# Audio tower on one core: clamp removed, causal mask moved from GpSimd to a TensorE product

## The chip, the cores and the metric

The kernel is written in Bass for one of the eight cores of a Trainium2 chip. A core has five engines that run their own instruction streams and meet at semaphores: TensorE (PE, matrix products; PEld is its load of the stationary operand), VectorE (DVE), ScalarE (ACT), GpSimd (POOL) and SyncE (SP, which here only issues DMAs). The metric is the device time of one launch, in microseconds. The kernel before takes 1479.08 us (median of three runs, 1477.64 to 1479.68).

## What is computed

Input: 32 clips of 80 mel bands and 750 frames. Four steps follow one another.

1. Tokens: windows of 8 frames, hop 4, times a 640 x 256 matrix, then a LayerNorm with gain and shift. 186 tokens of 256 features per clip, 5952 in all.
2. Attention: LayerNorm, q, k, v with 16 heads of 16 features, and in place of a softmax a squared softplus under a causal mask:

```
scores = jnp.einsum('bhqd,bhkd->bhqk', q, k) * hs ** (-0.5)
p = jax.nn.softplus(scores)
p = p * p
p = p * causal
attn = p / (jnp.sum(p, axis=-1, keepdims=True) + 1e-09)
```

   then attn times v, an output projection, and the residual sum.
3. LayerNorm, a router over 8 experts, top 2, and a table of at most 930 tokens per expert in order of arrival.
4. Each expert: 256 to 1024, ReLU, 1024 to 256, times the router weight, added to the tokens.

## The kernel before

The program has two stages. The first does steps 1 to 3, pair of clips by pair of clips (16 pairs, 372 tokens each); the second does step 4, expert by expert. The change touches the first stage only.

**Precision.** A product of two f32 operands is three products of halves: high x high, high x low, low x high. The halves are made by a rounding copy (ScalarE or VectorE, `..._hi`) and a subtraction (VectorE or GpSimd, `..._lo`, `x_lo`, `attn_lo`).

**Units.** Attention of one pair is cut into 12 units, numbered w = 0 to 11 by `unit(w)`: 2 groups of 8 heads, 2 clips, 3 parts. Parts 0 and 1 are 4 heads with keys 0 to 127 against all 186 queries (4 x 186 = 744 columns, in two banks of 372). Part 2 is all 8 heads with keys 128 to 185 against queries 128 to 185 (8 x 58 = 464 columns on 58 rows). Keys lie on partitions, queries on columns. A unit passes through:

- `scores` (TensorE, L1163, recorded at L1041): 3 products per bank, so 6 in parts 0 and 1, and 3 in part 2, into one of two score buffers (`s = 2 * (w % 2)`). It waits (L1166) until `soft` of unit w - 2 has read the buffer.
- `expo` (ScalarE, L658): Exp, with the factor 1/4 (SCALE) as scale, into a ring of four buffers `probs`.
- `clamp` (VectorE, L879): minimum with 2^60 in place, so that the logarithm stays finite.
- `loga` (ScalarE, L662): Ln(1 + e) in place. It waits for `clamp_done`.
- `soft` (VectorE, L889): the larger of that and the scaled score, which it reads from the score buffer. This gives softplus also where Exp was cut.
- `square` (ScalarE, L666).
- `causal` (GpSimd, L532): an affine_select that sets the entries with query < key to zero.
- `weigh` (TensorE, L1195 and L1202): squares times v, with a block of ones in v that makes the denominators. It waits for `causal_done`.

**Order.** No planner is at work. On each engine the instructions run strictly in the order written by `body(i, parity)`: for each w of pair i first the steps whose time falls on w, then the unit functions with a fixed lag, then the steps whose time falls on w + 0.5. VectorE does `soft` of unit w - 1 and then `clamp` of w; ScalarE `loga` of w - 1, `expo` of w, `square` of w - 2; GpSimd `causal` of w - 2; TensorE `weigh` of w - 3 and `scores` of w + 1. The steps are the other work of earlier and later pairs, at times relative to their pair's unit 0, in units. So while pair i is in attention, the tokens of later pairs are made (`tok_tiles`, `front_a` to `front_d`, `affine`, `x_hi`, `x_lo`), and the pairs before are projected, added and routed (`divide`, `scale_heads`, `project`, `residual`, `norm2`, `top_two`, `weights`, `ranks`, `places`, `lists`). Pairs 4 to 11 run in a hardware loop of two pairs per turn; the others are unrolled.

**Steps that the prediction speaks of.**
- `affine` on GpSimd: times gamma (L519), at w = 3.5, and plus beta (L514), at 4.5; `x_lo`: the low halves of the input, L505 at w = 6 and L507 at w = 6.5; `lists`: indirect DMAs that write the routing table (L547), at w = 2, 3 and 4; `attn_lo` (L540), at 7 and 8. In GpSimd's queue `causal` of units 0 to 4 stands between them.
- `front_c` on VectorE, at w = 5.5: mean and variance of the tokens, ending with `ve` (L812), for which ScalarE's `guess` waits in order; `front_d` at w = 7: L816, L817, L819 and the normalisation L824.
- The denominators: `weigh` of unit 11, `take_u` (ScalarE, to `u`), `move_den` (SP, four DMAs, L402), `divide` (VectorE at w = 3.5: `den_eps` L897, reciprocal L898), `move_rden` (L408), `spread_rden` (TensorE, L1099).
- `project` (TensorE at w = 9.5), `residual` (VectorE at w = 10.5, ending with L914, which is `h1_made`). SP's queue then holds, in order of issue: `keep_h0` (a copy of 372 KB to `h_kept`, L417, and, once that has landed, one to `h_next`, L422), `store_h1` (372 KB, L427), `store_tokens` (372 KB, L432, after `norm2`), `move_den`, `spread_q`, `move_rden`.

**Setup.** GpSimd makes constants (identity, tables), each counted in `pool_setup`. VectorE splits the weights: `split_rest` rounds the q and k weights (L780) and subtracts (L781); SP's later weight loads wait for that. At that time GpSimd clears `big` (L569).

Of the kernel before, what the change touches and what calls it, by code (L numbers as in the profile page):

```python
# [18 lines left out]
ALU = mybir.AluOpType  # L19
ACT = mybir.ActivationFunctionType  # L20
# [7 lines left out]
P = 128  # L28
EPS = 1e-5
DEN_EPS = 1e-9  # L30
LN_MAX = 2.0 ** 60
# [23 lines left out]
def audio_tower(nc, x, tok_w, biases, gamma, beta, wqk_t, wv_t, wp_t, wr_t, b_router, w_in, w_out,  # L55
# [39 lines left out]
    with ExitStack() as ctx:  # L95
# [24 lines left out]
        with ExitStack() as mem:  # L120
# [16 lines left out]
            ones_b = sb("ones_b", [P, T], BF16)  # L137
            expert_id = sb("expert_id", [P, E])
# [112 lines left out]
            clamp_done = sem("clamp_done")  # L251
# [3 lines left out]
            causal_done = sem("causal_done")  # L255
# [98 lines left out]
            def _(sp):  # L354
# [11 lines left out]
                def later_setup():  # L366
# [6 lines left out]
                    sp.wait_ge(pool_setup, 9)  # L373
# [98 lines left out]
            def _(pool):  # L472
                setup = [0]

                def made(ins, wait=False):
                    setup[0] += 1
                    ins.then_inc(pool_setup, 1)
                    if wait:
# [4 lines left out]
                made(pool.memset(before_f[:], 1.0))  # L483
                made(pool.memset(blank[:], 1 << 20), True)
# [7 lines left out]
                                        pattern=[[1, T]], channel_multiplier=-1))  # L492
                made(pool.iota(expert_id[:], pattern=[[1, E]], base=0, channel_multiplier=0,
# [26 lines left out]

                def causal(n, w):

                    ct, b, part = unit(w)
                    buf = probs[w % RING]
                    wait_apart(pool, square_done, n * UNITS + w + 1, pool_passed)
                    if part < 2:
                        a = buf.rearrange("p (h q) -> p h q", h=4)[:, :, 0:K0]
                        pattern = [[0, 4], [1, K0]]
                    else:
                        a = buf[0:K1, 0:HT * K1].rearrange("p (h q) -> p h q", h=HT)  # L530
                        pattern = [[0, HT], [1, K1]]
                    pool.affine_select(out=a, in_=a, compare_op=ALU.is_ge, fill=0.0, base=0, pattern=pattern,  # L532
                                       channel_multiplier=-1).then_inc(causal_done, 1)
# [33 lines left out]
                def body(i, parity):  # L567
# [4 lines left out]
                    for w in range(UNITS):  # L572
                        do(steps, i, parity, w, 0)
                        n, u_ = behind(i, w, 2)
                        if here(n):
                            causal(n, u_)
                        do(steps, i, parity, w, 1)
# [5 lines left out]
            def _(act):  # L583
                act.preload_act_table_set("natural_log_exp_and_others")
                act.wait_ge(pool_setup, 11)
# [64 lines left out]
                def expo(n, w):  # L650
                    s = 2 * (w % 2)
# [6 lines left out]
                    act.activation(dst, src, ACT.Exp, scale=SCALE).then_inc(exp_done, 1)  # L658
# [936 lines left out]
```

## Time and profile before

One execution was profiled; it took 1474.86 us, its instructions span 1472.9 us, and TensorE's mean granted clock was 0.856 of full speed.

| engine | busy us | share of the span | instructions |
|---|---|---|---|
| TensorE, products | 1155.0 | 78% | 8304 |
| TensorE, weight loads | 983.9 | 67% | 8304 |
| VectorE | 865.3 | 59% | 2138 |
| ScalarE | 681.9 | 46% | 1250 |
| GpSimd | 637.8 | 43% | 564 |

The first stage fills about the first 1085 us, the experts the rest, in which TensorE is busy without a pause. Of the first stage, the 192 units cost 135.3 us of `expo`, 136.1 of `clamp`, 142.0 of `loga`, 158.2 of `soft`, 141.1 of `square` on their engines and 130.4 of `causal` on GpSimd.

How to read it: busy time of TensorE is modelled and includes the pipeline's latency, so the distance from start to start of neighbouring products says more than the duration of one. A wait is given with what ended it. "issue" means that the engine waited for nothing that the profile shows.

### The profile page before, as it was taken

The page shows a single profiled execution, that of the slowest core. Times are in us where ns is not written, and L with a number is a line of the kernel's source. Part 1 is how long each engine was busy: PE and PEld are TensorE (multiplying, and loading weights), DVE is VectorE, ACT ScalarE, POOL GpSimd, SP SyncE. Part 2 cuts the span into 40 slices and gives each one's busy share as a digit, 9 for nine tenths or more (in the row PEclk, how much of TensorE's full clock was granted, in tenths as well). Part 3 has the DMA queues.
Part 4 walks back from the last instruction along what each step waited for, and adds up shares of the span by engine and source line. Part 5 has one row for each costly group of instructions (what it writes and reads, how often), then busy time and mean ns, then how long its engine had stood idle before and what let it go on. Part 6 is the DMA issues. An engine that isn't in the chain of part 4 may idle for free. (4 is left out here: it accounts for less than half of the span.)

```text
span 1472.9 us, 24118 instructions
## 1 busy us (share of the span) xinstructions
PE 1155.0 (78%) x8304; PEld 983.9 (67%) x8304; DVE 865.3 (59%) x2138; ACT 681.9 (46%) x1250; POOL 637.8 (43%) x564
## 2 busy tenths in 40 slices
PE   2567977968778687777877869765409999999997
PEld 2555856747566475656756648644309999999997
DVE  7276576766667657668766767655415444454441
ACT  1265655555455556555655556554204322233320
POOL 5133235354343525435354353334363464554543
PEclk8678988879788888887978889777659999999999
DMA  3111112122121212212222122121221333333422
GB/s 108 42 45 52 49 48 55 49 59 52 46 54 43 63 49 44 56 42 47 57 50 60 42 44 47 29 54 33 79 72 18 91 92 58 71 97 94 106 27 27
DMA packets 71925, 82.78 MB, mean 56 GB/s; under 512 B 25785, under 2 KB 62018, under 8 KB 71836
## 3 DMA queue, kind: packets, MB, share of 16 engines
q1 hardware_dynamic: 54428, 68.84, 17.2%
q0 software_dynamic: 17408, 12.85, 7.0%
q8 instruction: 44, 0.72, 0.2%
q14 instruction: 45, 0.37, 0.1%
HBM read 39.09 MB, written 20.01 MB: 40 GB/s over the span
## 5 line engine op out<-in xcount | busy, mean ns | idle before, releaser
L1041 PE MATMUL score<-big,kh 128*128 128x372 f32 (+1 forms) x640 | 223.6, 437 | 160.1 <-DVE probs_all L889 151.7
L532 POOL TENSOR_SCALAR_AFFINE_SELECT probs_all<-probs_all 128x512 f32<-128x512 f32 (+1 forms) x192 | 130.4, 680 | 500.5 <-ACT probs_all L666 499.5
L1041 PEld LDWEIGHTS score<-big,kh 128*128 128x128 f32 x640 | 126.7, 229 | 212.8 <-DVE probs_all L889 180.6
L889 DVE SCALAR_TENSOR_TENSOR probs_all<-score,probs_all 128x744 f32<-128x744 f32 (+1 forms) x192 | 158.2, 824 | 81.6 <-ACT probs_all L662 59.6
L662 ACT ACTIVATE probs_all<-probs_all 128x744 f32<-128x744 f32 (+1 forms) x192 | 142.0, 739 | 97.3 <-DVE probs_all L879 94.9
L658 ACT ACTIVATE probs_all<-score 128x744 f32<-128x744 f32 (+1 forms) x192 | 135.3, 705 | 109.9 <-PE score L1041 109.5
L1352 POOL DMA_INDIRECT out<-y,lists x64 | 116.0, 1813 | 141.3 <-DVE y L1445 132.3
L547 POOL DMA_INDIRECT table<-entry,place_i x96 | 126.7, 1320 | 60.9 <-issue 34.7
L1396 ACT ACTIVATE hh<-inner 128x468 fp32r<-128x468 f32 x128 | 71.8, 561 | 172.3 <-PE inner L1497 172.3
L879 DVE TENSOR_SCALAR probs_all<-probs_all 128x744 f32<-128x744 f32 (+1 forms) x192 | 136.1, 709 | 24.4 <-ACT probs_all L658 24.3
L1511 PE MATMUL rows<-w2l,hh 128*117 128x256 f32 x512 | 143.7, 281 | 0.0
L666 ACT ACTIVATE probs_all<-probs_all 128x744 f32<-128x744 f32 (+1 forms) x192 | 141.1, 735 | 0.0
L1436 DVE SCALAR_TENSOR_TENSOR hl<-inner,hh 128x468 fp32r<-128x468 f32 x128 | 82.6, 645 | 87.6 <-ACT hh L1396 87.6
L1041 PE MATMUL score<-big,kl 128*128 128x372 f32 (+1 forms) x320 | 128.1, 400 | 0.0
L1511 PEld LDWEIGHTS rows<-w2l,hh 128*117 128x117 f32 x512 | 91.5, 179 | 0.0
L1445 DVE TENSOR_SCALAR y<-rows,lists 117x256 f32<-117x256 f32 x64 | 30.9, 483 | 101.4 <-PE rows L1511 92.0
L1342 POOL DMA_INDIRECT got<-tokens,lists x64 | 69.1, 1080 | 49.2 <-issue 39.0
L540 POOL TENSOR_TENSOR al<-u,ah 128x372 fp32r<-128x372 f32 x64 | 61.8, 975 | 55.3 <-ACT ah L682 55.3
L1099 PE MATMUL work<-rden,pick 128*128 128x372 f32 x128 | 66.2, 637 | 22.8 <-DVE topd L936 15.1
L1041 PE MATMUL work<-mel_wh,xa 128*124 128x256 f32 x288 | 81.7, 291 | 0.0
L1041 PE MATMUL work<-mel_wl,xa 128*124 128x256 f32 x288 | 79.4, 290 | 0.0
L1497 PE MATMUL inner<-gth,big 128*128 128x468 f32 x256 | 77.3, 381 | 0.0
(181 smaller groups left out, 3098.0 us busy)
## 6 DMA issues: line engine op xcount, KB each, us to landing
xraw<-in_x SPq DMA_DIRECT2D x16, 745.5 KB, 4.2
big<-q_hl SPq DMA_DIRECT2D x256, 46.5 KB, 2.1
probs_all<-in_w_in SPq DMA_DIRECT2D x8, 1024.0 KB, 5.0
xraw<-in_w_out SPq DMA_DIRECT2D x8, 1024.0 KB, 7.5
h_next<-h SPq DMA_DIRECT2D x16, 372.0 KB
h_kept<-h_next SPq DMA_DIRECT2D x16, 372.0 KB
out<-h SPq DMA_DIRECT2D x16, 372.0 KB
tokens<-xn SPq DMA_DIRECT2D x16, 372.0 KB
```

What stands on the lines that cost most here:

```text
L532: pool.affine_select(out=a, in_=a, compare_op=ALU.is_ge, fill=0.0, base=0, pattern=pattern, channel_multiplier=-1).then_inc(causal_done, 1)
L547: pool.indirect_dma_start(out=table_dram[:, :], out_offset=bass.IndirectOffsetOnAxis(ap=place_i[:T, c, k:k + 1], axis=0), in_=entry[:T, c, ...
L658: act.activation(dst, src, ACT.Exp, scale=SCALE).then_inc(exp_done, 1)
L662: act.activation(whole(w), whole(w), ACT.Ln, bias=1.0).then_inc(ln_done, 1)
L666: act.activation(whole(w), whole(w), ACT.Square).then_inc(square_done, 1)
L879: dve.tensor_scalar(whole(w), whole(w), LN_MAX, None, ALU.min).then_inc(clamp_done, 1)
L889: dve.scalar_tensor_tensor(out=a, in0=x_, scalar=SCALE, in1=a, op0=ALU.mult, op1=ALU.max).then_inc(max_done, 1)
L1041: last = pe.matmul(o, lhs, rhs, start=(t == 0), stop=(t == len(terms) - 1))
L1352: pool.indirect_dma_start(out=out[:, :], out_offset=bass.IndirectOffsetOnAxis(ap=lists_sb[b][:S, s, 0:1].bitcast(U32), axis=0), in_=y[:S, ...
L1436: dve.scalar_tensor_tensor(out=hl[a][:, t, :], in0=inner[t % 4][:, 0:HALF], scalar=0.0, in1=words(hh[a][:, t, :]), op0=ALU.max, op1=ALU.su ...
L1497: last = pe.matmul(inner[t % 4][:, 0:HALF], w_[b][:, c, t * P:t * P + P], g_[:, a, c, :], start=(k == 0), stop=(k == 3 * CT - 1))
L1511: last = pe.matmul(rows[s % 2][:S, 0:D], h_[:, t, at:at + S], w_[b][:, t, :], start=(k == 0), stop=(k == 3 * ITILES - 1))
```

## The change

The clamp goes: Exp may overflow to infinity, and `soft` caps the logarithm at 41 before it takes the larger of it and the score. `loga` waits for `exp_done` directly. The factor 1/4 moves into the q weights (a scaling of 512 columns in the setup), so that the score buffer holds scaled scores. The causal mask is added to the scores before Exp: each accumulation group of `scores` begins with a bf16 product of the identity (stationary) and a table that is 0 where query >= key and -1e30 elsewhere; the squares of such entries come out as 0. GpSimd's `causal` goes, and `weigh` waits for `square_done`. The setup makes the tables: a memset and an affine_select on GpSimd, eleven copies to bf16 on VectorE.

```diff
-                    act.activation(dst, src, ACT.Exp, scale=SCALE).then_inc(exp_done, 1)
+                    act.activation(dst, src, ACT.Exp).then_inc(exp_done, 1)
...
-                    act.wait_ge(clamp_done, n * UNITS + w + 1)
+                    act.wait_ge(exp_done, n * UNITS + w + 1)
...
+                dve.tensor_copy(ident_b[:], ident[:]).then_inc(dve_setup, 1)
+                for h in range(2):
+                    dve.tensor_copy(future_b[:, h, :], future_f[:]).then_inc(dve_setup, 1)
+                for h in range(HT):
+                    dve.tensor_copy(future_b1[:, h, :], future_f[:, 0:K1]).then_inc(dve_setup, 1)
...
+                    link(dve.tensor_scalar(sv[:, :, 0:D], sv[:, :, 0:D], SCALE, None, ALU.mult))
                     link(dve.tensor_copy(qk_wh[:], sv))
...
-                def clamp(n, w):
-
-                    dve.wait_ge(exp_done, n * UNITS + w + 1)
-                    dve.tensor_scalar(whole(w), whole(w), LN_MAX, None, ALU.min).then_inc(clamp_done, 1)
...
-                    dve.scalar_tensor_tensor(out=a, in0=x_, scalar=SCALE, in1=a, op0=ALU.mult,
+                    dve.scalar_tensor_tensor(out=a, in0=a, scalar=SOFT_CAP, in1=x_, op0=ALU.min,
                                              op1=ALU.max).then_inc(max_done, 1)
...
-                        if here(i):
-                            clamp(i, w)
...
-                        n, u_ = behind(i, w, 2)
-                        if here(n):
-                            causal(n, u_)
...
-                        last = products(o, [(kh[:, ct, a:a + P], rhs[0]), (kh[:, ct, a:a + P], rhs[1]),
+                        future = future_b if part < 2 else future_b1
+                        last = products(o, [(ident_b[:, :], future[:].rearrange("p h q -> p (h q)")),
+                                            (kh[:, ct, a:a + P], rhs[0]), (kh[:, ct, a:a + P], rhs[1]),
                                             (kl[:, ct, a:a + P], rhs[0])])
...
-                    wait_apart(pe, causal_done, n * UNITS + w + 1, pe_passed)
+                    wait_apart(pe, square_done, n * UNITS + w + 1, pe_passed)
```

## Rows read from the trace of the kernel before

**Rows 1.** Waits: engine, tile, line, releaser: total us, times, longest us.
```profile
PE score L1041 <- DVE probs_all L889: 151.7, 72, 10.5
...
DVE den_eps L897 <- DMA den<-u: 97.7, 15, 12.6
...
DVE probs_all L889 <- issue: 21.5, 3, 7.2
```

**Rows 2.** Stretches: us; busy us of PE, PEld, DVE, ACT, POOL; clock; DMA share.
```profile
591.57:618.95 27.38, 22.30 (x199) 19.37 (x199) 16.70 (x54) 17.09 (x34) 14.47 (x14) 0.98 0.29 64
618.95:621.70 2.75, 0.00 (x0) 0.00 (x1) 2.72 (x4) 0.00 (x0) 1.27 (x1) 0.50 0.37 72
621.70:635.57 13.87, 9.82 (x55) 5.91 (x56) 12.47 (x33) 7.91 (x15) 6.65 (x6) 0.75 0.18 57
635.57:652.54 16.97, 16.68 (x114) 14.50 (x114) 10.20 (x29) 10.04 (x18) 4.82 (x6) 0.72 0.13 23
```

**Rows 3.** Timeline of SP's DMA issues: start us, us, line, out<-in, count.
```profile
591.74 0.72 SPq L417 DMA_DIRECT2D h_kept<-h_next  x1
...
603.51 4.43 SPq L432 DMA_DIRECT2D tokens<-xn  x1
609.71 5.35 SPq L402 DMA_DIRECT2D den<-u  x4
```

**Rows 4.** Timeline of TensorE, 372-column f32 products in a row.
```profile
517.81 0.51 PE L1041 MATMUL work<-xth,qk_wh 128*128 128x372 f32 x1
518.12 0.51 PE L1041 MATMUL work<-xtl,qk_wh 128*128 128x372 f32 x1
...
519.45 0.33 PE L1041 MATMUL work<-xtl,qk_wh 128*128 128x372 f32 x1
519.62 0.33 PE L1041 MATMUL work<-xth,qk_wl 128*128 128x372 f32 x1
```

**Rows 5.** Timeline of TensorE, bf16 products of ranks and the next.
```profile
589.27 0.20 PE L1041 MATMUL work<-seen_b,ones_b 124*124 124x8 bf16 x1
589.33 0.36 PE L1041 MATMUL work<-bias_rows,one_rows 128*124 128x256 f32 x1
589.53 0.28 PE L1041 MATMUL work<-p_wh,ah 128*124 128x256 f32 x1
```

**Rows 6.** Groups by line and shape: the wide clamp (busy us, mean ns).
```profile
L879 DVE TENSOR_SCALAR probs_all<-probs_all 128x744 f32<-128x744 f32 x128 | 79.9, 624 | 24.4 <-ACT probs_all L658 24.3
```

**Rows 7.** Timeline of VectorE, stretches B and C.
```profile
618.95 1.34 DVE L897 TENSOR_SCALAR den_eps<-den 96x62 f32<-96x62 f32 x1 [6.52 <-DMA den<-u]
...
625.73 1.88 DVE L812 TENSOR_SCALAR ve<-mv 124x3 f32<-124x3 f32 x1
...
630.73 0.14 DVE L816 TENSOR_TENSOR rb<-ra 124x3 f32<-124x3 f32 x1
630.91 1.12 DVE L817 SCALAR_TENSOR_TENSOR rc<-rb,ve 124x3 f32<-124x3 f32 x1
```

**Rows 8.** Timeline of GpSimd, the same stretches.
```profile
618.43 1.80 POOL L514 TENSOR_TENSOR h<-h,bet 124x768 f32<-124x768 f32 x1
...
625.30 2.29 POOL L505 TENSOR_TENSOR xb<-xraw,xa 128x994 fp32r<-128x994 f32 x1
...
630.72 1.29 POOL L507 TENSOR_TENSOR xa<-xraw,xa 128x497 fp32r<-128x497 f32 x1
```

**Rows 9.** Timeline of VectorE, a clamp in another period.
```profile
438.17 4.94 DVE L879 TENSOR_SCALAR probs_all<-probs_all 58x464 f32<-58x464 f32 x1
```

**Rows 10.** Timeline of GpSimd at that clamp.
```profile
440.58 2.27 POOL L505 TENSOR_TENSOR xb<-xraw,xa 128x994 fp32r<-128x994 f32 x1
```

**Rows 11.** Timeline of VectorE in the setup.
```profile
14.87 11.51 DVE L780 CAST qk_wh<-probs_all 128x1024 fp32r<-128x1024 f32 x1
...
31.93 0.43 DVE L785 CAST v_wh<-probs_all 128x512 fp32r<-128x512 f32 x1 [4.29 <-DMA probs_all<-in_wp_t]
```

**Rows 12.** Timeline of GpSimd in the setup.
```profile
15.79 10.04 POOL L569 MEMSET big<- 128x11904 f32 x1
```

More of the change, by code:

```diff
@@ L30 @@
 DEN_EPS = 1e-9
-LN_MAX = 2.0 ** 60
+SOFT_CAP = 41.0
+FUTURE = -1e30
 def words(ap):
@@ L137, in audio_tower @@
             ones_b = sb("ones_b", [P, T], BF16)
+            ident_b = sb("ident_b", [P, P], BF16)
+            future_f = sb("future_f", [P, N])
+            future_b = sb("future_b", [P, 2, N], BF16)
+            future_b1 = sb("future_b1", [P, HT, K1], BF16)
             expert_id = sb("expert_id", [P, E])
@@ L250, in audio_tower @@
             exp_done = sem("exp_done")
-            clamp_done = sem("clamp_done")
             ln_done = sem("ln_done")
@@ L254, in audio_tower @@
             square_done = sem("square_done")
-            causal_done = sem("causal_done")
             pv_done = sem("pv_done")
@@ L372, in later_setup @@
                                  wp_t.rearrange("(c p) n -> p c n", p=P)).then_inc(w_loaded, 16)
-                    sp.wait_ge(pool_setup, 9)
+                    sp.wait_ge(pool_setup, 11)
                     sp.dma_start(table_dram.rearrange("(p n) w -> p (n w)", p=96).bitcast(I32),
@@ L483, in _ @@
                 made(pool.memset(before_f[:], 1.0))
+                made(pool.memset(future_f[:], 0.0))
                 made(pool.memset(blank[:], 1 << 20), True)
@@ L492, in _ @@
                                         pattern=[[1, T]], channel_multiplier=-1))
+                made(pool.affine_select(out=future_f[:], in_=future_f[:], compare_op=ALU.is_ge, fill=FUTURE, base=0,
+                                        pattern=[[1, N]], channel_multiplier=-1))
                 made(pool.iota(expert_id[:], pattern=[[1, E]], base=0, channel_multiplier=0,
@@ L519, in affine @@
                     pool.tensor_tensor(h0[:T], xn[:T], g, ALU.mult).then_inc(h0_scaled, 1)
[L521 to L533, printed above, removed]
                 def attn_lo(n, groups):
@@ L584, in _ @@
                 act.preload_act_table_set("natural_log_exp_and_others")
-                act.wait_ge(pool_setup, 11)
+                act.wait_ge(pool_setup, 13)
                 act.wait_ge(dve_setup, 2)
@@ L770, in _ @@
                 dve.memset(seen_b[:], 0.0).then_inc(dve_setup, 1)
-                dve.wait_ge(pool_setup, 9)
+                dve.wait_ge(pool_setup, 11)
                 dve.tensor_copy(before[:], before_f[:]).then_inc(dve_setup, 1)
-                SETUP = 11
+                dve.tensor_copy(ident_b[:], ident[:]).then_inc(dve_setup, 1)
[3 more added lines that the diff above has]
+                    dve.tensor_copy(future_b1[:, h, :], future_f[:, 0:K1]).then_inc(dve_setup, 1)
+                SETUP = 22
                 dve.wait_ge(dve_setup, SETUP)
@@ L1172, in scores @@
                         h = part * 4 + 2 * j
+                        if w == 0 and j == 0 and isinstance(n, int) and n == 0:
+                            pe.wait_ge(dve_setup, 22)
                         if part < 2:
@@ L1213, in project_and_rank @@
                     project(n, (2,))
-                pe.wait_ge(pool_setup, 11)
+                pe.wait_ge(pool_setup, 13)
                 steps = [
```

## The prediction

> **What bounds the kernel now.** I read four views in this order: the waits, busy time by stretch, SP's issues, and the timelines of single engines. The table above gives no engine more than 78%, so no engine is the bound everywhere. The waits [rows 1] show two: TensorE's first score product of a unit waits 151.7 us in total for VectorE's `soft` (L889), and VectorE waits 97.7 us in 15 times for the copy of the denominators. One wait is a queue in front of TensorE, the other a DMA in front of VectorE, and both come once per pair of clips.
>
> I then cut one period of the steady loop, 60.97 us, at four events [rows 2]: the end of `residual` (591.57), the start of `den_eps` (618.95), the first score product of unit 5 (621.70), that of unit 8 (635.57), and the next end of `residual` (652.54). The reader is to see four different limits:
> - A, 27.38 us: TensorE is busy 22.30. The end is set by SP's queue [rows 3]: the copy `h_kept` goes out right after `residual` (591.74), `tokens` is issued at 603.51 and the `den` copies at 609.71 behind it, and VectorE, which stands at `divide`, gets `den` at 618.95. Everything on this path moves bytes that were released by `residual`.
> - B, 2.75 us: VectorE alone (`den_eps`, reciprocal, `soft` of unit 3), which frees the score bank for unit 5.
> - C, 13.87 us: TensorE busy 9.82, VectorE 12.47. VectorE's queue is the limit and TensorE loses 4.05 us.
> - D, 16.97 us: TensorE busy 16.68. TensorE is the limit.
>
> So a saving counts in B, C and D only, and an added TensorE product counts in D and, once VectorE is no longer the limit, in C.
>
> **The change part by part, against the profiled execution's 1474.86 us.**
>
> *Mask products.* Two products per unit of 372 columns in parts 0 and 1, one of 464 columns in part 2: 20 per pair. The trace has no wide bf16 product. Neighbouring 372-column f32 products start 0.31 us apart where the clock is at its lower level (517.81 to 518.12) and 0.17 apart at the upper (519.45 to 519.62) [rows 4]; the narrow bf16 products of `ranks` start 0.06 apart, and the 256-column f32 product after them takes a slot of 0.20 [rows 5] where 0.17 x 256/372 makes 0.12, so 0.08 more for the change of type. Bounds per product: 0.06 from the narrow ones; 0.39 from 0.31 plus 0.08. I take the f32 spacing, 0.17 or 0.31 (464 columns: 0.21 or 0.39), because it has the same width; a mask cannot gain time.
>  In A stand units 11 and 0 to 4, ten products, 1.7 us at the upper level (its granted clock is 0.98 [rows 2]). They lie in TensorE's idle 5.1 us of A and 2.75 of B: cost nothing; without that cover 1.7. Six of them come before the heads of unit 11, so the `den` issue moves from 609.71 to some 610.7, still behind the bytes of `tokens` in the queue.
>  In C stand units 5, 6, 7: 0.39 + 0.62 + 0.34 = 1.35 (clock rising, 0.75 on average). In D units 8, 9, 10: 0.39 + 0.62 + 0.34 = 1.35, less the 0.1 or so that the 0.29 idle can hide: +1.3.
>
> *Clamp gone.* A wide clamp takes 0.62 us on average [rows 6]; three stand in C (units 4, 5, 6): 1.9. ScalarE's `loga` now follows its own `expo` and waits for no VectorE instruction, so the logarithm of unit 4 is ready before `soft` asks for it.
>
> *Causal gone from GpSimd.* Its own duration is not on a path in this period. What matters is that `affine` and `x_lo` stand behind it in GpSimd's queue. In C, `x_lo` (L505, 2.29 us from 625.30) [rows 8] starts late because of it and holds up VectorE's `ve` (L812), a 3-element instruction that takes 1.88 us [rows 7]; L507 (630.72) does the same to L817, 1.12 us. Their neighbour L816, of the same size, takes 0.14 [rows 7], so 1.7 + 0.95 = 2.65 us of VectorE's path in C are waiting for GpSimd. Without `causal`, the two `lists` and both `affine` steps come some 3 us earlier (two selects and the waits for their squares are gone): L514 at about 615.4, L505 right behind it, 617.2 to 619.5; L507 right after ScalarE's split, some 5 us earlier. Both then miss L812 and L817. Bounds of this gain: 0 (they land on other VectorE instructions) and 2.65; I take most of it.
>  C then is the larger of VectorE's 13.87 - 1.9 - 2.65 = 9.3 and TensorE's 9.82 + 1.35 = 11.2. What is late next is TensorE: C = 11.2, a gain of 2.7.
>  B: `den_eps` took 1.34 because L514 ran from 618.43 to 620.23 [rows 7, 8]. Now L505 runs there until some 619.5: `den_eps` ends near 619.7 and not 620.29. Bounds: -1.1 (nothing in its way) and +2.2 (a whole L505 ahead of it). I take -0.5.
>
> *Where this could be wrong by a rule.* A clamp was once stuck for 4.94 us, from 438.17 to 443.11 [rows 9], and left VectorE only when L505 (440.58, 2.27) [rows 10] had ended; before that L514 and a select had run back to back. So VectorE does not slip in between two GpSimd instructions that follow each other closely.
>  The Trainium skill, "SBUF — State Buffer", section "SBUF: two separate sides", states that the port pair shared by VectorE and GpSimd is an exclusive lock: who starts first holds it for the whole instruction, and the other is fully blocked. By that rule removing the selects is no plain gain, since it lets L514 and L505 run without a pause; the trace agrees with the lock in rows 9 and 10.
>
> *Setup.* VectorE has eleven small copies more and one scaling of 512 columns, ahead of the split of the weights. The split's cast (L780) took 11.51 us behind GpSimd's clearing of `big`, 10.04 us [rows 11, 12]; the new copies stand in line before it and wait in its place. Eleven at 0.2 (between the 0.14 of a tiny instruction [rows 7] and the 0.43 of a copy of 512 columns [rows 11]) and one of 0.43 make 2.7 us; bounds 0.4 (the copies slip in before the clearing) and 11 x 0.43 + 0.43 = 5.2. All later work waits for the split: +2.7.
>  `soft` with operands exchanged, `Exp` without scale, q's weights scaled once: 0, since the instructions keep their number, shape and memories.
>
> **The sum.** Per period 0 (A) - 0.5 (B) - 2.7 (C) + 1.3 (D) = -1.9. From the second pair to the last there are 14 periods: -27. In three of them VectorE stands still for some 7 us in A for no reason that the profile shows (L889, 21.5 us in 3 times [rows 1]) and that stall, not `den`, sets the end of A, so that some masks of A count: +1 each, +3. Setup +2.7. Tail and the expert stage: the latter has none of the changed instructions; in the tail I count 0. Together -21: 1454 for an execution like the profiled one. The median of the runs shown is 1479.08, 4.2 above the profiled; so **1458**.
>
> **Rivals.**
> - *The clock stays up.* For: the granted clock is 0.75 in C and 0.72 in D [rows 2], i.e. more than half of D at 1.2 GHz, after the stalls of C, which shrink. Against: the stall in A and B, after which it falls first, remains. If half of D's 9.5 us at the lower level went to the upper, 2.4 less per period: -33, 1425. Chance 0.15.
> - *Only the clamps come back.* The two waits for GpSimd in C remain in some other place. VectorE's path in C is 13.87 - 1.9 = 12.0, so C gains 1.9: 14 x (-0.5 - 1.9 + 1.3) + 5.7 = -10; with half of the 1.9 lost again to waits for TensorE +3. Middle -4: 1475. For: L505 must run somewhere near the start of C. Against: it is free to start before. Chance 0.14.
> - *`den_eps` is locked out* by the uninterrupted L514 and L505: +2.2 and not -0.5 in the eleven periods where `den` is the limit, +30 against the sum: 1488, slower. It decides when L505 starts less than its 2.3 us before `den` lands. For: rows 9 and 10. Against: `lists` and the wait for `h_next` time L505, by my working it is over 0.6 after the landing. Chance 0.13.
> - *The mask is dearer*, the other sign too: the change of type drains the array or the weight load of the identity is exposed, in front of every score group (L1041). If a product costs 0.3 more, 10 of them in C and D make +3.0 per period, +42 and some in A: 1502. It decides from 0.19 more per product (1.9 gained, ten products). Against: the one change of type in rows 5 costs 0.08. Chance 0.13.
>  The Trainium skill, "TensorE: Matmul & The Clock Gate", section "Weight-path perf modes — Fast Weight Load (FWL) and DoubleRow", has weights of 128 columns that are not FP32 loaded faster, which speaks against this rival; no run here shows a 128-column bf16 load.
>
> **How the numbers follow.** Forecast 0.45 (its own range 1446 to 1470), rivals 0.15, 0.14, 0.13, 0.13. Range 1428 to 1494: it leaves out the far half of the first rival and most of the last. Within 0.2% (3 us, about what a measurement of this kernel can tell from no change) fall parts of the second and third: 0.07. Faster: 0.45 + 0.15 + 0.10 = 0.70. Slower 0.23.
>
> **What would show it.** Right: one period near 59; between the end of `residual` and `den_eps` still 27 us; TensorE's wait for L889 down from 151.7 us to some 90 and mostly at unit 5; `ve` (L812) at 0.2; start-to-start 0.17 or 0.31 for the mask products; `den_eps` below 0.8. Wrong: `den_eps` at 2 or more (third rival), mask products above 0.4 apart (fourth), a granted clock above 0.85 from unit 5 to `residual` (first), L812 or L817 still above 1 (second), or an interval from `residual` to `den_eps` that moves by more than 1, which would overthrow the reading of A.

## Result, and the profile after

The changed kernel takes 1408.14 us (median of four runs, 1407.21 to 1410.07) against 1478.53 of the kernel before on the same chip: ratio 0.9525, 95% interval 0.9509 to 0.9542. Forecast were 1458 in a range from 1428 to 1494: the direction was right, the gain was 70 us and not 21, and the time lies below the range.

The page of the changed kernel, busy time of each engine and the granted clock in 40 slices (9 is 90% or more of full speed):

```profile
PE 1131.8 (81%) x8624; PEld 958.4 (68%) x8624; DVE 705.6 (50%) x1958; ACT 676.3 (48%) x1250; POOL 509.0 (36%) x374
...
PEclk9698999989889899899899989976569999999999
```

TensorE got 320 products more and is busy 23 us less than the 1155.0 before. More work in less busy time means that the same products ran at a higher clock: the mean granted clock is 0.902, before 0.856.

One period of the changed kernel in the four stretches of [rows 2] (columns as there; A from `residual` to `den_eps`, B to the first score product of unit 5, C to that of unit 8, D to the next `residual`):

```profile
669.45:697.81 28.36, 23.57 (x209) 19.93 (x209) 12.76 (x49) 17.86 (x35) 13.77 (x9) 0.93 0.30 64
697.81:699.42 1.61, 0.01 (x1) 0.01 (x2) 1.58 (x4) 0.00 (x0) 0.00 (x0) 0.50 0.34 64
699.42:710.02 10.60, 9.85 (x61) 6.38 (x62) 8.64 (x30) 7.15 (x14) 3.17 (x3) 0.77 0.24 78
710.02:724.59 14.57, 13.51 (x120) 11.27 (x120) 8.03 (x25) 9.70 (x18) 1.91 (x2) 1.00 0.14 27
```

The last line is the one to read against [rows 2]: D has six products more and lasts 14.57 us in place of 16.97, at a clock of 1.00 in place of 0.72, and TensorE is idle in it for 1.06 us in place of 0.29.

The same cuts made in 14 periods of each trace, and their means (us; "falls" counts the periods, of the first 13, in whose D the clock goes to its lower level, "low" is the time at the lower level per period of these 13, twice the missing share of the clock times the length; the last period is left out in both, since its D has less work):

| kernel | A | B | C (TensorE idle) | D (TensorE idle) | falls | low | period |
|---|---|---|---|---|---|---|---|
| before | 28.29 | 2.20 | 13.91 (3.49) | 16.31 (1.19) | 11 | 19.2 | 60.71 |
| after | 28.80 | 2.21 | 10.73 (0.98) | 14.40 (1.11) | 0 | 9.7 | 56.15 |
| E1 no mask | 29.07 | 2.43 | 10.53 (1.18) | 14.43 (1.36) | 2 | 12.1 | 56.46 |
| E2 clamp gone alone | 28.54 | 2.17 | 11.76 (2.04) | 15.10 (0.84) | 9 | 16.0 | 57.58 |
| E3 mask moved alone | 28.61 | 2.39 | 12.18 (2.10) | 15.11 (1.48) | 1 | 10.8 | 58.29 |
| E4 late `soft` | 28.80 | 2.32 | 13.93 (4.14) | 14.98 (0.15) | 13 | 15.0 | 60.02 |
| E5 mask twice | 29.20 | 2.34 | 11.25 (0.58) | 14.68 (0.94) | 0 | 10.0 | 57.46 |
| E6 `x_lo` waits | 28.74 | 2.00 | 10.63 (1.02) | 14.39 (1.11) | 0 | 8.9 | 55.77 |
| E7 `den` first | 23.29 | 2.50 | 12.21 (2.14) | 14.40 (1.11) | 0 | 7.4 | 52.40 |
| E9 filler in before | 28.74 | 2.31 | 14.10 (2.03) | 15.71 (1.62) | 7 | 17.3 | 60.86 |
| E10 `den` first in before | 22.99 | 3.05 | 15.75 (4.23) | 16.00 (2.00) | 8 | 16.5 | 57.78 |

The two profiled spans, 1472.9 and 1405.7, differ by 67.2 us. Of these the 14 periods give 63.9 (A +0.5, B 0.0, C -3.2, D -1.9 each), the first pair 7.5 (from the first `Exp` to its `residual` 99.1 before, 91.6 after); the setup costs 2.8 and the tail 1.3.

Waits of the changed kernel (engine, tile, line, releaser: total us, times, longest), which answer to [rows 1]:

```profile
PE score L1030 <- DVE probs_all L880: 129.8, 72, 10.8
DVE den_eps L888 <- DMA den<-u: 122.4, 16, 13.9
...
DVE probs_all L880 <- issue: 23.0, 3, 7.7
```

The wait in front of TensorE fell by 22 us, the wait for the denominators rose by 25: VectorE, with less to do, now arrives earlier at the same DMA. The three unexplained stalls are still there.

The price of a mask product, from the timeline of TensorE (start us, duration, line; x2 marks two neighbours):

```profile
638.22 0.33 PE L1030 MATMUL score<-future_b,ident_b 128*128 128x372 bf16 x1 [0.79 <-DVE probs_all L880]
638.26 0.64 PE L1030 MATMUL score<-big,kh 128*128 128x372 f32 x2
638.74 0.33 PE L1030 MATMUL score<-big,kl 128*128 128x372 f32 x1
638.91 0.33 PE L1030 MATMUL score<-future_b,ident_b 128*128 128x372 bf16 x1
...
646.01 0.49 PE L1030 MATMUL score<-future_b,ident_b 128*128 128x372 bf16 x1 [0.88 <-DMA big<-q_hl]
...
647.23 0.53 PE L1030 MATMUL score<-future_b,ident_b 128*128 128x372 bf16 x1
```

Four products, the mask among them, take 0.69 us at the upper level (638.22 to 638.91) and 1.22 at the lower (646.01 to 647.23): 0.17 and 0.31 each, the prices of [rows 4]. The change of type costs nothing that shows. The weight load of the identity is shorter than that of the keys (groups of the page: busy us, mean ns):

```profile
L1030 PEld LDWEIGHTS score<-future_b,ident_b 128*128 128x128 bf16 x320 | 31.8, 99 | 217.6 <-DVE probs_all L880 154.7
...
L1030 PEld LDWEIGHTS score<-big,kh 128*128 128x128 f32 x640 | 130.9, 217 | 0.9
```

The 128-column load takes 99 ns in bf16 and 217 in f32, each a mean over both levels of the clock. The Trainium skill, "TensorE: Matmul & The Clock Gate", section "Weight-path perf modes — Fast Weight Load (FWL) and DoubleRow", says that 128 weights that are not FP32 load faster; these two rows agree.

### The profile page after: what moved, and what is told of

The parts are those of the page before. It is cut to its first block and busy times, and to the rows that moved or that the text cites. A ratio compares the mean times of both kernels' runs of the same rounds, so it can differ in the third digit from the quotient of the medians.

```text
span 1405.7 us, 24185 instructions
## 1 busy us (share of the span) xinstructions
PE 1131.8 (81%) x8624; PEld 958.4 (68%) x8624; DVE 705.6 (50%) x1958; ACT 676.3 (48%) x1250; POOL 509.0 (36%) x374
## 5 line engine op out<-in xcount | busy, mean ns | idle before, releaser
L539 POOL DMA_INDIRECT table<-entry,place_i x96 | 126.0, 1313 | 353.2 <-DVE place_i L986 272.1
L1030 PE MATMUL score<-future_b,ident_b 128*128 128x372 bf16 (+1 forms) x320 | 118.0, 369 | 145.7 <-DVE probs_all L880 129.8
L1030 PE MATMUL score<-big,kh 128*128 128x372 f32 (+1 forms) x640 | 234.9, 452 | 0.0
L880 DVE SCALAR_TENSOR_TENSOR probs_all<-probs_all,score 128x744 f32<-128x744 f32 (+1 forms) x192 | 156.6, 821 | 115.2 <-ACT probs_all L652 91.9
L1030 PEld LDWEIGHTS score<-future_b,ident_b 128*128 128x128 bf16 x320 | 31.8, 99 | 217.6 <-DVE probs_all L880 154.7
L1030 PEld LDWEIGHTS score<-big,kh 128*128 128x128 f32 x640 | 130.9, 217 | 0.9
L1030 PE MATMUL score<-big,kl 128*128 128x372 f32 (+1 forms) x320 | 118.7, 371 | 0.0
L525 POOL TENSOR_TENSOR h<-xn,gam 124x768 f32<-124x768 f32 x16 | 29.1, 1821 | 158.2 <-DVE xn L820 158.1
```

Source lines behind the costliest of these rows:

```text
L539: pool.indirect_dma_start(out=table_dram[:, :], out_offset=bass.IndirectOffsetOnAxis(ap=place_i[:T, c, k:k + 1], axis=0), in_=entry[:T, c, ...
L880: dve.scalar_tensor_tensor(out=a, in0=a, scalar=SOFT_CAP, in1=x_, op0=ALU.min, op1=ALU.max).then_inc(max_done, 1)
L1030: last = pe.matmul(o, lhs, rhs, start=(t == 0), stop=(t == len(terms) - 1))
```

## Experiments

Between the D that was forecast and the D that was measured lie 45 us, for which two explanations stood against each other (each expectation spells out its own theories). **The clock:** before, a second fall of the clock makes TensorE look full in D; that fall follows the waits of C, and with these gone it doesn't come. **The path:** the removed instructions themselves (clamps, selects) were on the path that ends D, and the clock only follows.

**E1: no mask products.** The causal mask is left out of the changed kernel.

```diff
-                        last = products(o, [(ident_b[:, :], future[:].rearrange("p h q -> p (h q)")),
-                                            (kh[:, ct, a:a + P], rhs[0]), (kh[:, ct, a:a + P], rhs[1]),
+                        last = products(o, [(kh[:, ct, a:a + P], rhs[0]), (kh[:, ct, a:a + P], rhs[1]),
```

> The changed kernel without the mask products (and without causal): the causal mask is left out, everything else stays. Theory 1 (TensorE's clock stays up in D because the stall in C went, which waits for clamps and GpSimd had made): the granted clock in D stays 1.0 as after the change (D 14.57 us), and D loses five products of 0.17 to 0.21 us: D 13.7, C 0.9 to 1.4 shorter too, A unchanged near 28.5 (set by SP's queue): 1.9 to 2.3 us less in each of 14 periods, 1378 to 1384 us. Theory 2 (the mask products themselves keep the array busy enough and hold the clock up): without them the second fall of the clock comes back, D is 15.5 or more with a granted clock below 0.85, and the time is 1408 or above.

Measured: 1404.46 us, ratio to before 0.9514 (0.9498 to 0.953), within the uncertainty of the changed kernel's. 320 products less bring nothing that can be told apart: neither the 1378 to 1384 that the one theory expected nor the 1408 or more of the other. Two D stretches of E1:

```profile
592.49:606.82 14.33, 12.99 (x114) 10.99 (x114) 8.04 (x25) 9.70 (x18) 1.92 (x2) 1.00 0.14 27
875.46:891.30 15.84, 14.50 (x114) 12.34 (x114) 8.12 (x25) 9.82 (x18) 1.91 (x2) 0.89 0.13 26
```

At clock 1.00 the masks' absence saves 0.24 us in D (14.33 for 14.57), where six products at 0.17 would be 1.0: they lie in TensorE's idle time. In two periods the clock falls, as it never does with the masks. So the masks are nearly free, and at most a small help to the clock.

**E2 and E3: each half of the change alone.** E2 takes the changed kernel and returns `causal` to GpSimd in place of the mask products (the clamp stays away, the tables are still built); E3 returns the clamp and keeps the mask products.

```diff
# E2
-                        last = products(o, [(ident_b[:, :], future[:].rearrange("p h q -> p (h q)")),
...
-                    wait_apart(pe, square_done, n * UNITS + w + 1, pe_passed)
+                    wait_apart(pe, causal_done, n * UNITS + w + 1, pe_passed)
# E3
-                    act.wait_ge(exp_done, n * UNITS + w + 1)
+                    act.wait_ge(clamp_done, n * UNITS + w + 1)
...
+                    dve.tensor_scalar(whole(w), whole(w), LN_MAX, None, ALU.min).then_inc(clamp_done, 1)
```

> Half of the change: the clamp is gone, the mask is GpSimd's select on the squares as before, no mask product. Theory 1a (the clamps on VectorE made the stall in C): C falls from 14.2 to about 12 and D to 14.0 at a clock near 1.0 (no mask products in it): about 1478 - 14 x 4.5 = 1415 us. Theory 1b (GpSimd's late x_lo, which holds up L812 and L817 on VectorE, made it): only the clamps' own 1.9 us leave C, D stays at 16 with the clock falling a second time in most periods: about 1478 - 14 x 2 = 1450 us, with L812 still near 1.9 us.

> The other half: mask on TensorE, no select on GpSimd, but VectorE's clamp back between Exp and Ln (as in the kernel before). Theory 1a (clamps make the stall): C 13 or more, D 16 to 17 with a second fall of the clock: 1455 to 1475 us. Theory 1b (GpSimd's select makes it): C about 12, D 14.6 at full clock: 1420 to 1430 us. A clamp that is locked out for some us behind GpSimd's affine and x_lo may show in single periods in either.

Measured: E2 1428.17 us, ratio 0.9679 (0.9663 to 0.9695); E3 1439.93, ratio 0.9762 (0.9746 to 0.9778). Either half alone brings half of the gain or more: -47 and -35 us against the 1475.35 of before in these runs, together 82 where the change brings 70. Both times lie between the expected ones, so neither half is the cause by itself, and neither is the clock: E2 gains more than E3 although its clock is low for 16.0 us per period and that of E3 for 10.8. Three D stretches, two of E2 and (last line, another kernel) one of E3:

```profile
612.35:627.66 15.31, 15.31 (x114) 13.60 (x114) 8.13 (x25) 9.93 (x18) 4.32 (x6) 0.79 0.13 26
898.46:912.79 14.33, 13.06 (x114) 10.99 (x114) 8.03 (x25) 9.71 (x18) 4.33 (x6) 1.00 0.14 27
```

```profile
613.15:628.18 15.03, 13.57 (x120) 11.28 (x120) 9.70 (x29) 9.92 (x18) 1.91 (x2) 1.00 0.13 25
```

E2's two lines have the same 114 products and differ only in the clock. With 0.79 TensorE is busy for all of 15.31 us and looks like the limit; with 1.00 the same work is done in 14.33 and 1.27 are idle. With the clamp back but the clock up (E3), D is 15.03 with TensorE busy 13.57: at that level TensorE is not the limit. It waits there for `soft` (1.0 us in one piece), so the longer chain over ScalarE and VectorE is the likely one; this is argued and not shown.

**E4: one late `soft`.** The changed kernel, with an unused reduction of some 3.2 us on VectorE ahead of `soft` of unit 6, in C.

```diff
+                    if w == 6:
+                        dve.tensor_reduce(bias_raw[:, 0, 0:6],
+                                          pick[:].rearrange("p (a g) d -> p a (g d)", a=1).broadcast_to([P, 6, 4 * P]),
+                                          AX.X, ALU.add)
```

> The changed kernel with one added VectorE instruction of about 3.3 us (a reduction of 3072 columns, its result unused) ahead of soft of unit 6, once per pair, which puts a stall of some 3 us back before unit 8's scores. Theory 1 (a stall there makes the clock fall again in D): C +2.5 to +3, the clock falls a second time near unit 8, D from 14.57 to 16 or more: +4 to +5 us in each of 14 periods, 1465 to 1478 us. Theory 2 (the mask products hold the clock up): C +2.5 to +3 alone, D 14.6: 1443 to 1450 us.

Measured: 1468.23 us, ratio 0.9946 (0.9919 to 0.9973): the added instruction costs 3.9 us per period and nearly all of the gain. C and D of one period:

```profile
618.24:632.75 14.51, 10.28 (x61) 6.55 (x61) 12.13 (x31) 7.27 (x14) 3.17 (x3) 0.74 0.16 54
632.75:647.99 15.24, 15.24 (x120) 13.03 (x120) 8.13 (x25) 9.82 (x18) 1.91 (x2) 0.84 0.13 26
```

D of this kernel has the work of the changed kernel, instruction for instruction, and all that differs is a wait of TensorE in C (4.1 us idle for 1.0). Its clock falls in 13 of 13 periods, TensorE is "full" again, and D is longer. So a wait in C is enough to bring the second fall back. The price of that fall is small here, however: of the 3.9 us C gives 3.2, the length of the added instruction, and D only 0.6 (15.0 for 14.4; 16 or more was expected). Over 14 periods that is 45 us and 8, and 5.5 more come before the first `residual`. That the time lies in the range expected by the clock (1465 to 1478), and not in the other (1443 to 1450), is therefore mostly luck: without D's 8 it would lie between the two.

**E5: every mask product twice** (adding the mask a second time changes nothing that is used).

```diff
-                        last = products(o, [(ident_b[:, :], future[:].rearrange("p h q -> p (h q)")),
+                        mask = (ident_b[:, :], future[:].rearrange("p h q -> p (h q)"))
+                        last = products(o, [mask, mask,
```

> The changed kernel with two mask products per bank in place of one (20 more per pair; the table is added twice, which changes nothing that is kept). Theory 1 (at the upper clock level D is not bound by TensorE: it idles 1.1 us there, and e1 won only 0.24 us in D for five products less): a product costs its 0.17 or 0.31 us of TensorE, C +1.0 to 1.4, D +0 to 0.3, A nothing: +14 to +24 us, 1422 to 1432 us. The forecast's reading (D is bound by TensorE): D +0.85 as well, +26 to +32 us, 1434 to 1440.

Measured: 1423.62 us, ratio 0.9637 (0.9603 to 0.9671): +15 us. D takes +0.29 (14.86 for 14.57), C +0.5, A +0.4 per period. One D:

```profile
607.27:622.13 14.86, 13.92 (x124) 11.83 (x125) 8.04 (x25) 9.70 (x18) 1.91 (x2) 1.00 0.14 27
```

The second set costs in D what E1 gave for the first, a quarter of its slots; in C, where the idle time is used up (0.58), it costs more. A is longer because `den` is issued 0.9 us later after `residual` (20.8 for 19.8 in the mean) and lands 0.5 sooner after its issue.

**E6: `x_lo` held back** on GpSimd until the reciprocals of the denominators are made.

```diff
+                        need(pool, inv_made, n - 2)
                         pool.tensor_tensor(xb[:], xin[:, 0:2], xa[:, 0:2].bitcast(F32), ALU.subtract).then_inc(xl_made, 1)
```

> The changed kernel with GpSimd's x_lo waiting until the reciprocal of the denominators is made, so that L514's successor can't run in front of den_eps. If the lock on the port that VectorE and GpSimd share made the two long den_eps (4.41 and 3.35 us, in the periods with B of 5.8 and 4.8): every B at 1.6 to 2.2 us, den_eps at 0.2 to 1.3, about -7 us: 1400 to 1403. Rival: x_lo then falls on ve (L812) or topd in C, which gives the 7 us back: 1406 to 1412.

In the changed kernel `den_eps` takes 0.19 us in 12 periods, and in two it is stuck. One of the two, VectorE and below it GpSimd (timeline):

```profile
409.52 4.41 DVE L888 TENSOR_SCALAR den_eps<-den 96x62 f32<-96x62 f32 x1 [3.40 <-DMA den<-u]
...
408.49 1.30 POOL L539 DMA_INDIRECT table<-entry,place_i  x1 [0.30 <-issue]
409.82 1.82 POOL L520 TENSOR_TENSOR h<-h,bet 124x768 f32<-124x768 f32 x1
411.60 2.27 POOL L511 TENSOR_TENSOR xb<-xraw,xa 128x994 fp32r<-128x994 f32 x1
```

`den_eps` ends at 413.93, when L511 ends (413.87), not when L520 ends (411.64). It begins 0.30 us before L520, while GpSimd still issues the indirect DMA L539 (until 409.79), so the order of the starts alone does not tell who gets through. Held back, L511 no longer takes part, and what is left is L520 (same place in E6):

```profile
409.12 2.56 DVE L889 TENSOR_SCALAR den_eps<-den 96x62 f32<-96x62 f32 x1 [3.04 <-DMA den<-u]
```

Measured: 1400.28 us, ratio 0.9484 (0.9457 to 0.9512), 0.4% below the changed kernel and as expected, though the two intervals overlap. The Trainium skill, "SBUF — State Buffer", section "SBUF: two separate sides", has the pair of ports as an exclusive lock held for a whole instruction; the 4.41 us agree with the lock, and show besides that the waiting side can still stand behind the next GpSimd instruction.

**E7: the denominators first in SP's queue.** The changed kernel, with the stores of `out` and `tokens` issued behind the copies of the denominators, q and the reciprocals, and no longer just ahead of them.

```diff
                 def body(i, parity):
-                    if here(i - 2):
-                        store_tokens(count(i - 2), rows_at(tokens_pairs, i - 2))
                     if here(i - 1):
                         move_den(i - 1)
...
+                    if here(i - 2):
+                        store_h1(count(i - 2), rows_at(out_pairs, i - 2))
+                        store_tokens(count(i - 2), rows_at(tokens_pairs, i - 2))
...
-                    if here(i - 1):
-                        store_h1(count(i - 1), rows_at(out_pairs, i - 1))
```

> The changed kernel with SP's order turned: the den copies, q's spread and rden go out before the stores of out and tokens (744 KB per pair), which follow behind them. If A is set by the queue of SP's DMAs (den waits behind bytes of out and tokens): VectorE's wait at den_eps falls from 7.8 to 3 or less, A from 28.8 to 23 to 25, and 14 periods win 4 to 5 us each: 1340 to 1355 us. Rival (A is set by TensorE, ScalarE and the heads of unit 11, and den would come as late without the stores): A moves by less than 1, 1400 to 1410.

Measured: 1347.76 us, ratio 0.9107 (0.9082 to 0.9132), as expected. SP's issues ahead of `den_eps`, first in the changed kernel (there at 697.81), then in E7 (there at 552.15); then the four stretches of E7:

```profile
679.35 0.34 SPq L430 DMA_DIRECT2D out<-h  x1
679.80 6.34 SPq L435 DMA_DIRECT2D tokens<-xn  x1
688.17 5.08 SPq L405 DMA_DIRECT2D den<-u  x4
```

```profile
538.79 0.66 SPq L425 DMA_DIRECT2D h_next<-h  x1
548.54 2.33 SPq L405 DMA_DIRECT2D den<-u  x4
```

```profile
529.84:552.15 22.31, 21.48 (x189) 18.40 (x189) 12.76 (x49) 14.67 (x30) 8.39 (x6) 1.00 0.18 36
552.15:554.77 2.62, 2.00 (x22) 1.54 (x22) 1.65 (x3) 2.62 (x6) 2.40 (x2) 0.95 0.53 73
554.77:566.87 12.10, 10.23 (x65) 6.54 (x61) 10.05 (x30) 7.83 (x15) 6.17 (x5) 0.73 0.38 89
566.87:581.44 14.57, 13.51 (x120) 11.27 (x120) 8.03 (x25) 9.70 (x18) 1.92 (x2) 1.00 0.25 72
```

`den` is issued 18.7 us after `residual` in both. From its issue to `den_eps` it is 9.6 us with the stores ahead and 3.6 without; A falls from 28.36 to 22.31 and TensorE is now busy in 21.48 of it. So the reading of A, bytes in SP's queue, holds. The three periods with VectorE's 7 us stall stay at 28.4 to 28.6.

**E8: the mask tables later.** The changed kernel, with the eleven copies put after the split of the weights.

```diff
-                dve.tensor_copy(ident_b[:], ident[:]).then_inc(dve_setup, 1)
...
                 split_rest()
+                dve.tensor_copy(ident_b[:], ident[:]).then_inc(dve_setup, 1)
...
```

> The changed kernel with only the eleven copies of the mask tables (identity and the five copies of the two table widths) put after the split of the weights on VectorE, not before it. If the +2.8 us in the setup are these copies in line before the split, the first Exp comes 2 to 2.5 us earlier and the time is 1405 to 1406.5 us. If they are the scaling of the q weights or something else, the first Exp stays at 65.4 and the time at 1408.

Measured: 1410.79 us, ratio 0.9539 (0.951 to 0.9567); no gain, the first `Exp` comes at 65.6 (65.4 in the changed kernel). VectorE's setup in the changed kernel, then in E8:

```profile
15.22 11.24 DVE L763 CAST ident_b<-ident 128x128 bf16<-128x128 f32 x1
...
26.64 0.87 DVE L767 CAST future_b<-future_f 128x58 bf16<-128x58 f32 x8
27.55 0.43 DVE L775 TENSOR_SCALAR probs_all<-probs_all 128x512 f32<-128x512 f32 x1
```

```profile
15.51 11.15 DVE L770 TENSOR_SCALAR probs_all<-probs_all 128x512 f32<-128x512 f32 x1 [0.21 <-DMA probs_all<-in_wqk_t]
...
36.59 0.89 DVE L1023 CAST future_b<-future_f 128x58 bf16<-128x58 f32 x8
```

Whoever is first behind GpSimd's clearing waits 11 us. In E8 the subtraction of the split starts at 27.42 in place of 28.73 (26.41 before the change), but the copies now stand at 36.1, ahead of the first LayerNorm, which starts at 37.38 in place of 37.16. So the cost was moved, not hidden. The copies make some 1.3 us of the 2.3 by which the change delays the split; the rest are the scaling and a clearing that ends half a microsecond later (26.38 for 25.83).

**E9: a filler in the kernel before.** 24 narrow bf16 products on TensorE (1.56 us) ahead of its wait for unit 8's scores. Nothing reads the columns that they write; but they write into a bank in which sums of the attention stand, and the kernel's output does not stay what it was, so it serves for timing alone. It was meant as E4 turned round: TensorE less idle in C, and no other work removed.

```diff
+                    if w == 8:
+                        for _ in range(24):
+                            pe.matmul(heads_out[0][0:T, 400:500], before[:, :], ones_b[:, 0:100], start=True, stop=True,
+                                      skip_group_check=True)
```

> The kernel BEFORE the change with 24 added narrow bf16 products (100 columns, result unused) on TensorE ahead of its wait for unit 8's scores, i.e. in the stall of C; nothing else is changed. Theory 1 (it is TensorE's idling in C that lets the clock fall a second time in D): the granted clock in D goes from 0.82 to above 0.95, D from 16.3 to about 15.4 us (what it is in the two periods of before with the clock at 1.00), C +0 to 0.5: -6 to -13 us, 1465 to 1472. Rival (the fall follows from something else, or C's end is what counts): D stays at 16.3, 1478 to 1490 us.

Measured: 1477.06 us, ratio 0.9986 (0.9974 to 0.9999): missed, the time hardly moved. C and D of two periods:

```profile
629.93:643.79 13.86, 11.30 (x80) 7.33 (x80) 12.46 (x33) 7.91 (x15) 6.64 (x6) 0.77 0.19 59
643.79:660.76 16.97, 15.56 (x114) 13.65 (x114) 10.18 (x29) 10.03 (x18) 4.81 (x6) 0.80 0.13 24
...
755.19:769.34 14.15, 12.96 (x79) 8.34 (x79) 12.75 (x33) 8.03 (x15) 6.62 (x6) 0.62 0.18 56
769.34:784.64 15.30, 13.34 (x117) 10.99 (x115) 10.26 (x29) 9.83 (x18) 4.73 (x6) 1.00 0.14 25
```

Of 13 periods 6 have no fall in D (2 in the kernel before); D is 14.4 to 15.45 in these and 16.4 to 17.0 in the others. So D's mean falls by 0.6, which is the clock alone, since no clamp or select is gone; A (+0.45) and C (+0.2) took it back. But the low stretch of those six periods is not gone: it lies in C, where the clock is 0.60 to 0.64 (0.71 to 0.81 in the others). Per period 17.3 us are at the lower level, 19.2 in the kernel before. The filler mostly moved the fall from D into C, so this run does not show that less idle time keeps the clock up.

**E10: the order of E7 in the kernel before.** The diff is that of E7.

> The kernel before, with only SP's order of issue changed: the copies of the denominators, the spread of q and the copies of the reciprocals go out ahead of the stores of tokens and h1, as in e7_den_first. The question is whether the gain of that reordering (60 us on the changed kernel) and the gain of the change (70 us) are two separate ones. Theory 1 (they are: A is set by SP's queue, C and D by VectorE and the clock): A falls by 5 to 6 us per period here too, C and D stay at 14 and 16 to 17 us with the clock of D at 0.72 to 0.85, the tail falls by 8: 1385 to 1405 us. Theory 2 (the reordering helps the changed kernel only because masks and the lost clamps made room in A): A falls by less than 3 us per period, 1425 us or more. Theory 3 (a shorter A, in which TensorE waits less, also keeps the clock up in D): D at 1.00 in most periods and the time near 1370.

Measured: 1426.66 us, ratio 0.9625 (0.9602 to 0.9647). A falls by 5.3 per period, as theory 1 of the expectation had it, but C grows by 1.8, so the time is outside its 1385 to 1405. It lies in the range of theory 2, whose mechanism (A less than 3 shorter) did not come. One period:

```profile
576.47:598.30 21.83, 19.83 (x176) 17.52 (x177) 16.70 (x54) 14.42 (x29) 9.42 (x10) 1.00 0.19 36
598.30:601.35 3.05, 2.43 (x27) 1.88 (x25) 3.02 (x4) 2.71 (x5) 2.65 (x2) 1.00 0.39 72
601.35:617.87 16.52, 11.60 (x59) 7.00 (x55) 15.12 (x33) 7.92 (x15) 10.29 (x9) 0.59 0.37 102
617.87:633.17 15.30, 13.30 (x114) 10.96 (x114) 10.27 (x29) 9.82 (x18) 4.71 (x6) 1.00 0.15 27
```

The clock now falls in C (0.59) in place of A and B. The reordering alone brings 54 us, the change alone 70, both (E7) 131: two gains that nearly add up.

**B1: E6, E7 and E8 together.**

> The best version that the runs so far point to: the change, plus the denominators first in SP's queue (e7_den_first, 1348), plus x_lo held back until the reciprocal of the pair two before is made (e6_x_lo_waits, 8 us less on the changed kernel), plus the eleven copies of the mask tables after the split of the weights and not before it. If the three are independent: 1348 - 6 - 2.5 = 1340 us, range 1333 to 1346. If the den copies that now come early leave nothing for x_lo to collide with, the second gives nothing or a loss: 1345 to 1352.

Measured: 1346.07 us, ratio 0.9092 (0.9074 to 0.9109), not to be told from E7. With `den` early, E6's wait has nothing left to avoid (the longest `den_eps` is 0.96 us in E7 and 2.78 in B1). E7's edit is all that is worth keeping of the three.

## Why the prediction failed, step by step

- **D, "TensorE is the limit": the step that failed.** The forecast charged the masks with +1.3; measured is -1.9, and 14 times these 3.2 us is 45 of the 46 us between the forecast change and the measured one (67.2 - 21); the other terms were off too, A and B by 7 us each, C, the first pair and the loop turns by 7, 7.5 and 3 the other way, and nearly cancel. TensorE was busy 16.68 of 16.97 us because its clock was low for some 9.5 us of them (0.72 [rows 2]). Two cuts of that same D, one at either level, and a C and D of the next period, all in the kernel before:

```profile
634.70:645.10 10.40, 9.24 (x43) 7.82 (x43) 7.92 (x25) 6.75 (x13) 4.21 (x5) 0.51 0.08 33
645.10:652.54 7.44, 7.44 (x72) 6.68 (x71) 3.14 (x5) 3.29 (x5) 0.61 (x1) 1.00 0.29 51
...
684.79:701.32 16.53, 11.73 (x59) 7.01 (x55) 15.13 (x33) 7.86 (x15) 10.32 (x9) 0.59 0.22 57
701.32:716.67 15.35, 13.35 (x114) 11.00 (x114) 10.27 (x29) 9.81 (x18) 4.77 (x6) 1.00 0.15 27
```

  At the lower level TensorE gets 43 products done in 10.40 us, at the upper 72 in 7.44. The last line is the same work as the D of [rows 2], in the next period, where the clock was up in all of D: 15.35 us with 2.0 idle. It was there to be read beforehand, and says that D at the upper level has room for the masks. That period was not shorter for it: its low stretch lay in C (0.59), which took 16.53 us in place of 13.87.
- **What D's fall is made of.** Means of the first 13 periods: 16.39 before, 14.57 after. The clock: 16.39 to 15.35, the two periods of before at 1.00: -1.04. The clamps at clock 1.00: 15.35 to 14.33, E2's, which still has the selects: -1.02. The selects: nothing beyond that, E1 without them has 14.33 too. The masks: 14.33 to 14.57: +0.24. So the clock and the path each made about half of D's fall, and the forecast had only the smallest of the three, at five times its size. The split depends on its order (with the masks in and the selects gone, the clamps cost 0.46, E3's 15.03 against 14.57) and its first part on two periods.
- **Why the clock holds.** In the changed kernel it falls around the wait for `den`, and at the loop turns in A, but in D never; before, it fell once more at the end of C or in D in 11 of 13 periods. With it the time at the lower level halves, from 19.2 us per period to 9.7. E4 brings the second fall back with nothing but a wait of TensorE in C; E9 does not show the converse. The first rival ("the clock stays up", chance 0.15) names what happened, but is only about half of what D gained; its argument against itself, that the stall in A and B remains, was true and beside the point, since it concerns the first fall. What exactly decides stays open: E2 and E3 have the same idle time in C (2.04 and 2.10) and fall in 9 and in 1 of 13, and E7, with 2.14, in none.
- **C, -2.7: right in size** (-3.2). `ve` (L812, now L808) takes 0.17 in most periods, and the clamps are gone. That TensorE is late next is not shown, for the reason that holds for D: its 9.85 of 10.60 us stand at clock 0.77. The one C of the changed kernel at 1.00 stands behind a loop turn and lasts 11.30 us, where the two others behind one take 10.97 and 12.01 at 0.74 and 0.72; TensorE is idle in it for 3.27 us, 1.8 of them for a copy of q, so what is late next stays open:

```profile
528.72:540.02 11.30, 8.03 (x64) 4.65 (x61) 10.00 (x30) 7.70 (x15) 6.73 (x5) 1.00 0.33 88
```

- **A, 0: right in kind, +0.5.** E7 shows the queue that sets it. The rise is `den` issued 0.4 us later in the mean, which the forecast had put at 1.0 and counted as nothing.
- **B, -0.5: not seen** (0.0). `den_eps` takes 0.19 in 12 periods; in the other two it was locked out for 4.41 and 3.35 us. The third rival thus came in 2 of 14 periods, and its price (2.2 for a whole L505) was low: B is 4.2 and 3.2 us longer there.
- **The mask's price, 0.17 or 0.31: right;** the fourth rival is out.
- **Setup +2.7: right in size** (+2.8), of other parts (E8). **Loop-turn periods +3: nothing seen.** **First pair: forgotten.** The sum began with the second pair; the first gave 7.5 us. Either half of the change gives nearly all of it (6.3 in E2, 7.3 in E3); a likely reason, not shown, is that its units run with little other work beside them, so that a shorter chain per unit shows at once.
- **TensorE's wait for `soft`, 151.7 to some 90:** 129.8. The part in C fell by 20 us (31.3 to 10.8), that in A and B by 6 (102.7 to 97.2), that outside the 14 periods by 10; in D it grew by 14 (1.3 to 14.9), for there TensorE, at the upper level, now has time to wait.

## What to carry to other kernels

Busy time of TensorE in a stretch at the lower clock says nothing about a bound: look for the same stretch at the upper level elsewhere in the trace, and take its idle time; and look where the low stretch went in that period, for it may lie in the stretch before. When a change shortens waits of TensorE, ask not only which fall of the clock remains but how many falls there are per period, and price each; price the first turn of the loop as well as the steady ones. And a small transfer on the critical path, queued behind large stores that nobody waits for, can be worth as much as the arithmetic around it: 60 us here by moving two stores behind it.

## What the runs showed of the hardware

- The clock's second fall: 10 us at the lower level (634.70 to 645.10, clock 0.51) come in four periods of before, in which TensorE idles for 3.9 to 5.7 us in pieces in C; in the changed kernel, with 0.7 to 1.6 us there in 12 periods and 3.3 in one, no fall comes in D. In two more periods of before, with 5.0 and 4.8 us idle in C, D stays at 1.00 and the low stretch (13.7 us) lies in C. The Trainium skill, "TensorE: Matmul & The Clock Gate", section "Part 1: The HAM clock gate (the "warmup" mystery)", ties the granted clock to how busy TensorE has been; E4 agrees in direction, and E2 and E3 show that the idle time of C alone does not decide.
- A VectorE instruction of 0.19 us stood for 4.41 us until two GpSimd instructions in a row had ended, the second as well as the first (also 3.35 us here, and 4.23, 4.15 and 3.75 in E1).
- A bf16 mask product between f32 products takes the slot of an f32 product of the same width and no more (0.17 us at the upper level, 0.31 at the lower, 372 columns); the load of 128 bf16 columns takes 99 ns, of f32 217, in the mean over both levels.
- VectorE's stall of some 7 us (at most 7.2 to 7.7) at three loop turns, for which the profile names no releaser, is in every kernel here (21.5 to 24.0 us in sum) and stays unexplained.
